# A graph layer on one core: a new order of the head, and reciprocal degrees spread over the partitions by DMA through DRAM

## The chip, the cores and the metric

The kernel runs on 1 core of one Trainium2 chip. The metric is device time in microseconds. A core has TensorE (PE; its weight loads are listed apart as PEld), VectorE (DVE), ScalarE (ACT), GpSimd (POOL) and SyncE (SP). In this kernel SP issues nearly all DMAs, in program order, from one queue.

## What is computed

Two mean-aggregating graph layers over 3125 nodes and 53125 edges sorted by destination, a residual and a row normalisation:

```
def sage_conv(x, edge_index, Wl, bl, Wr):
    msg = x[src]
    agg = segment_sum(msg, dst)
    cnt = segment_sum(ones, dst)
    agg = agg / maximum(cnt, 1.0)[:, None]
    return agg @ Wl.T + bl + x @ Wr.T
h = relu(sage_conv(x, edges, W1l, b1l, W1r))      # 256 -> 512
out = sage_conv(h, edges, W2l, b2l, W2r)          # 512 -> 256
y = layernorm(x + out)
```

## The kernel before

The nodes are cut into 7 strips: six of 500 nodes (4 tiles of 125) and one of 125. For each strip the kernel builds a count matrix in SBUF (how many edges go from each source to each destination of the strip), so that an aggregate is a product of TensorE with the node rows, which are split into a high and a low fp16 part (`parts`). The counts of a strip come from 25 windows (W): VectorE makes two one-hot tables for a batch of two windows (`hot_batch`, L758), TensorE multiplies them, ScalarE stores the result (L1057).

**The head** runs until the first strip is counted. `first_plan` is a hand-written list of pieces that TensorE and ScalarE follow in order: C counts rows to find where the edges of each pane begin (0: the first strip; 1: the other six), T turns a block of the weights, X and U make x @ W1r for strips 0 to 3 (X turns x, U multiplies), R turns the edges of a strip into slots, G sums degrees, M and P turn and spread the maximum of x from which VectorE finds a scale, S makes a high part on ScalarE, D and O check that the edges suit this method, and J is a branch on that check (`flag`). VectorE's order is written out by hand beside it (L863 to L909): `find_rows` and `find_edges` prepare the gathers of POOL, `max_piece` takes the maximum of one of four pieces of x, `take_scale` takes the scale, `low_part` makes a low part.

**The steps** 0 to 6 follow, one for each strip; `step_plan` gives the order for all engines. A (25 pieces, t = 0 to 24) is the aggregate; from step 1 on its first half of features is complete midway. F is VectorE's `take_sums` (L780), which multiplies the aggregate by the scale and by `inverse`, the reciprocal degrees of the strip, the same row on all 128 partitions. H (m, half) is the hidden layer; half 1 needs both F. Steps 0 to 3 have only half 1. Z is the second layer's products. The windows of the next strip are put between these pieces by planned time. G and R for the strip after next lie among the A pieces.

`inverse` is made by piece B, after A3 of each step: TensorE multiplies a column of `rdegree` (125 partitions by 4 tiles), broadcast to 128 columns, by the identity, into a PSUM bank, and ScalarE copies the bank (L1076). `rdegree` of strip s is made by VectorE in step s - 2 (`take_degree`, L739); of strips 0 and 1 in the head and early in step 0.

SP's `step` (L493) issues, in this order: in step 1 the spill of the first counts (`spill(1)`); after the residual rows of the step before are stored, the load of x rows (`load_xs`); in step 5, after the last window is stored, the load of the last x rows; in step 1, after the whole aggregate of step 1 is summed, the load of the second copy of the weights (2048 KB, L509); in step 6 the first loads of z; and then the stores of z and of the residual rows as they are made.

Of the kernel before, what the change touches and what calls it, by code (L numbers as in the profile page):

```python
# [5 lines left out]
def bass_sage_resnorm(nc: bass.Bass, x: bass.AP, src: bass.AP, dst: bass.AP, w1l: bass.AP, b1l: bass.AP,  # L6
# [15 lines left out]
    P = 128  # L22
    N, D = x.shape
# [48 lines left out]
    early_dram = nc.dram_tensor("counts_strips01", [2, P, ST * SB], fp16, kind="Internal").ap()  # L72
    z_dram = nc.dram_tensor("z_rows", [T, ST, D], fp32, kind="Internal").ap()
# [3 lines left out]
    with ctx:  # L77
# [163 lines left out]
        inverse_summed = sem("inverse_summed")  # L241
# [117 lines left out]
        def first_plan():  # L359

            plan = [("C", 0), ("C", 1), ("T", 0), ("T", 1), ("X", (0, 0)), ("X", (0, 1)), ("U", (0, 0)), ("U", (0, 1)),
# [3 lines left out]
            for s in range(1, HOIST):  # L365
                rest += [("X", (s, 0)), ("X", (s, 1))] + [("U", (s, m)) for m in range(HT)]
                if s == 1:
                    rest += [("T", 2), ("T", 3)]
            rest += [("T", k) for k in range(4, WBANKS)]
            after = {5: [("M", 0)], 7: [("P", 0)], 9: [("D", 0), ("S", 0)], 10: [("O", 0)], 12: [("J", 0), ("S", 1)],  # L370
                     14: [("S", 2)], 16: [("S", 3)], 18: [("S", 4)], len(rest) - 1: [("R", 1)]}
# [17 lines left out]
        def step_plan(s, build):  # L389
# [12 lines left out]
            for t in range(ST):  # L402
# [3 lines left out]
                if t == 3:  # L406
                    pieces.append(("B", 0, 0.8 * weight))
# [14 lines left out]
            total = sum(time for what, _, time in pieces if s < NFULL - 1 or what in "ABRG")  # L422
# [30 lines left out]
        def _(sp):  # L453
# [38 lines left out]

            def step(s, build):  # L493
                tiles, _ = tiles_of(s)
                if s == 1 and build:
                    sp.wait_ge(window_stored, 2 * WPS)
                    spill(1)
# [7 lines left out]
                if s == 1:  # L505
                    sp.wait_ge(early_out[1], 16)
                    sp.wait_ge(agg_summed, 2 * FT)
                    sp.wait_ge(w_stored, 16)
                    sp.dma_start(weights_later, wT_dram).then_inc(w_back, 16)  # L509
                if s == NFULL:  # L510
                    prefetch_z()
# [22 lines left out]
            with sp.If(slow > 0):  # L534
# [8 lines left out]
                load_xs(0)  # L543
                spill(0)
# [3 lines left out]
            with sp.Else():  # L548
                load_xs(0)
                store_weights()  # L550
# [99 lines left out]
        def _(dve):  # L650
# [118 lines left out]
            def take_sums(s, k):  # L769
# [3 lines left out]
                if k == 0:  # L773
                    dve.wait_ge(inverse_ready, s + 1)
# [97 lines left out]
            find_rows(1, NG, 2)  # L872
            max_piece(0)
            max_piece(1)
            dve.wait_ge(tables_ready, 3)
# [13 lines left out]
            take_scale(0)  # L889
            dve.wait_ge(ends_summed, 1)  # L890
# [5 lines left out]
            hot_batch(0, 7)  # L896
# [3 lines left out]
            def finish_first():  # L900
                hot_batch(0, 8)
                join_rows(1)
                for i in range(9, batches_in(0)):
                    hot_batch(0, i)
                for c in range(NSPLIT):
                    dve.wait_ge(high_ready, c + 1)
                    low_part(x_in[0:T, c * XC:(c + 1) * XC, :], c * XC, XC, 0)
                    if c == 1:
                        take_slots(1)  # L909
# [113 lines left out]
        def _(act):  # L1023
# [41 lines left out]
            def step(s, build):  # L1065
# [3 lines left out]
                for what, n in step_plan(s, build):  # L1069
                    if what == "W":  # L1070
                        store_window(s + 1, n)
                    elif what == "B":
                        act.wait_ge(inverse_summed, s + 1)
                        if s:
                            act.wait_ge(agg_ready, s * FT)
                        A.copy(inverse[:, 0:cols], bank[DEG][:, 0:cols]).then_inc(inverse_ready, 1)  # L1076
# [82 lines left out]
        def _(pe):  # L1159
# [60 lines left out]
            def sum_degrees(g):  # L1220
# [4 lines left out]
                else:  # L1225
                    pe.wait_ge(degree_read, g)
                    pe.wait_ge(inverse_ready, max(g - 1, 1))
# [36 lines left out]
            def step(s, build):  # L1264
# [7 lines left out]
                for what, n in step_plan(s, build):  # L1272
# [6 lines left out]
                    elif what == "B":  # L1279
                        pe.wait_ge(rdegree_ready, 1 + NG if not build else min(s + 2, NG) if s else 1)  # L1280
                        if s:
                            pe.wait_ge(inverse_ready, s)
                        for i in range(tiles):
                            c = s * TPS + i
                            ins = mm(bank[DEG][:, i * T:(i + 1) * T], rdegree[0:T, c:c + 1].broadcast_to([T, P]),
                                     ident[0:T, 0:T])
                        ins.then_inc(inverse_summed, 1)
# [196 lines left out]
```

## Time and profile before

| | |
|---|---|
| median of 3 runs | 549.82 us (548.61 to 549.87) |
| the profiled execution's own time | 547.29 us |
| its span | 545.4 us, 6743 instructions |
| TensorE busy | 512.0 us (94%) |
| VectorE busy | 236.1 us (43%) |
| ScalarE busy | 170.6 us (31%) |
| GpSimd busy | 48.4 us (9%) |
| granted TensorE clock, mean | 0.986 |

The span runs from the first to the last recorded instruction; the time holds 1.9 us around it. Busy shares are means over stages: the head, 0 to 80 us of this execution, is much less filled by TensorE than what follows. In a timeline a line is a run of like instructions: its start, its length, and in brackets the idle time before it with what ended it. Lengths of neighbouring TensorE lines overlap a little.

### The profile page before, as it was taken

How to read it: one execution, taken by the hardware profiler on the slowest of the kernel's cores; microseconds unless marked ns; L12 is line 12 of the kernel's file. 1: busy time of each engine (PE TensorE's matmuls, PEld its weight loads, DVE VectorE, ACT ScalarE, POOL GpSimd, SP SyncE). 2: the span in 40 equal slices, each digit the busy share in tenths (PEclk: the TensorE clock that was granted, in tenths of full speed). 3: DMA queues.
4: the chain of work that ended last, by engine and by line, in shares of the span. 5: the costliest groups of instructions: out<-in, count | busy, mean ns of one | idle time of the engine just before them, and what ended most of it. 6: DMA issues, size and time to landing. Idle time of an engine off the chain costs nothing.

```text
span 545.4 us, 6743 instructions
## 1 busy us (share of the span) xinstructions
PE 512.0 (94%) x2630; PEld 291.8 (53%) x2630; DVE 236.1 (43%) x541; ACT 170.6 (31%) x319; POOL 48.4 (9%) x40
## 2 busy tenths in 40 slices
PE   2967688999999999999999999999999999999995
PEld 2634354545554554455455544544965666666663
DVE  4663268654465565364544424100143163323232
ACT  1345472342334334322533342311223031111111
POOL 5601102000210220040001000010000000000000
PEclk9997799999999999999999999999999999999999
DMA  6670218002731300130021001200538722111211
GB/s 156 115 180 8 51 58 340 0 11 67 280 136 38 103 1 0 29 93 1 9 67 38 0 11 45 60 11 9 142 80 302 306 81 80 47 52 44 56 42 34
DMA packets 23710, 43.44 MB, mean 80 GB/s; under 512 B 3280, under 2 KB 20810, under 8 KB 22907
## 3 DMA queue, kind: packets, MB, share of 16 engines
q1 hardware_dynamic: 21723, 41.53, 25.2%
q0 software_dynamic: 896, 0.90, 0.7%
q10 hardware_dynamic: 1056, 0.53, 0.3%
q8 instruction: 23, 0.38, 0.3%
q14 instruction: 12, 0.10, 0.1%
HBM read 24.85 MB, written 18.10 MB: 79 GB/s over the span
## 4 chain that ended last, share of the span: by engine, by line
PE 88%; DVE 5%; ACT 2%; DMA 2%; issue 1%; SPq 0%; ACTq 0%; DVEq 0%
PE bank L1163 87%; DVE parts L765 2%; DVE work L758 1%; ACT parts L1050 1%; DMA work<-z_rows 1%; DMA counts<-in_dst 1%; DVE counts L853 1%; PE bank L1187 0%; DVE piece_max L696 0%; PE bank L1198 0%; ACT counts L1057 0%; ACT counts L1043 0%; PE bank L1323 0%; ACT work L1154 0%; ACT counts L1047 0%
## 5 line engine op out<-in xcount | busy, mean ns | idle before, releaser
L1163 PE MATMUL bank<-counts 128*128 128x500 f32 (+4 forms) x450 | 192.3, 561 | 3.8 <-ACT counts L1043 3.6
L758 DVE TENSOR_TENSOR work<-work 128x1024 f16<-128x1024 f16 (+4 forms) x164 | 105.0, 686 | 106.6 <-PE bank L1163 106.5
L1163 PE MATMUL bank<-counts,parts 125*128 125x500 f16 (+1 forms) x700 | 145.7, 351 | 1.4 <-ACT counts L1057 1.4
L1163 PE MATMUL bank<-parts,counts 125*125 125x512 f16 x625 | 135.5, 379 | 1.0 <-DVE parts L765 1.0
L1057 ACT CAST counts<-bank 128x500 f16<-128x500 f32 (+1 forms) x157 | 90.0, 577 | 116.8 <-PE bank L1163 116.8
L1163 PEld LDWEIGHTS bank<-parts,counts 125*125 125x125 f16 x625 | 85.1, 136 | 51.1 <-DVE parts L765 1.9
L1163 PEld LDWEIGHTS bank<-counts 128*128 128x128 f32 (+2 forms) x450 | 77.4, 192 | 57.6 <-issue 50.0
L1163 PEld LDWEIGHTS bank<-counts,parts 125*128 125x128 f16 x700 | 61.5, 97 | 55.2 <-issue 2.9
L1163 PEld LDWEIGHTS bank<-work 128*128 128x128 f16 x625 | 49.0, 100 | 59.8 <-issue 41.7
L1163 PE MATMUL bank<-work 128*128 128x125 f16 x625 | 62.5, 223 | 4.3 <-DVE work L758 2.1
L988 DVE SCALAR_TENSOR_TENSOR work<-bank,udegree,work 125x256 f32<-125x256 f32 x25 | 12.1, 483 | 77.0 <-PE bank L1163 59.7
L1154 ACT ACTIVATE work<-work,deviation 125x256 f32<-125x256 f32 x25 | 15.0, 600 | 87.8 <-DVE deviation L1007 87.8
L799 DVE TENSOR_REDUCE zmax<-bank 125x1 f32<-125x256 f32 x25 | 10.6, 425 | 64.8 <-ACT counts L1101 64.8
L606 POOL DMA_INDIRECT work<-in_dst,chunk_index x7 | 11.3, 1611 | 175.6 <-DVE work L707 156.9
L624 POOL TENSOR_TENSOR xs<-xs,b_row 125x1024 f32<-125x1024 f32 x6 | 15.3, 2553 | 125.0 <-PE bank L1323 107.0
L1101 ACT COPY counts<-bank 125x256 f32<-125x256 f32 x25 | 9.3, 372 | 33.8 <-PE bank L1163 33.8
L1093 ACT ACTIVATE counts<-counts,b1T 128x500 f32<-128x500 f32 x16 | 11.4, 712 | 17.4 <-DVE counts L790 17.4
L780 DVE SCALAR_TENSOR_TENSOR counts<-bank,scale,inverse 128x500 f32<-128x500 f32 (+1 forms) x14 | 9.4, 679 | 16.0 <-PE bank L1163 16.0
L790 DVE TENSOR_TENSOR counts<-bank,counts 128x500 f32<-128x500 f32 x16 | 10.9, 679 | 11.0 <-PE bank L1163 10.3
L1047 ACT COPY counts<-bank 128x500 f32<-128x500 f32 x16 | 9.2, 577 | 18.7 <-PE bank L1163 18.7
L1163 PE MATMUL bank<-ones,counts 128*100 128x1 f16 x49 | 4.5, 225 | 10.2 <-DVE counts L853 10.2
L1093 ACT ACTIVATE counts<-bank,b1T 128x500 f32<-128x500 f32 (+1 forms) x12 | 6.9, 573 | 20.9 <-PE bank L1163 20.9
(105 smaller groups left out, 219.4 us busy)
## 6 DMA issues: line engine op xcount, KB each, us to landing
counts_strips<-counts SPq DMA_DIRECT2D x2, 3125.0 KB, 13.8
counts<-counts_strips SPq DMA_DIRECT2D x1, 6250.0 KB, 19.6
z_rows<-counts SPq DMA_DIRECT2D x25, 120.0 KB
work<-z_rows SPq DMA_DIRECT2D x5, 600.0 KB
work<-residual_rows SPq DMA_DIRECT2D x25, 120.0 KB
out_dram<-work SPq DMA_DIRECT2D x25, 120.0 KB
xs<-in_x SPq DMA_DIRECT2D x6, 480.0 KB
residual_rows<-xs SPq DMA_DIRECT2D x5, 480.0 KB
```

Of the source, the lines that this page charges most:

```text
L606: G.indirect_dma_start(to, None, ap.rearrange("(e o) -> e o", o=1), bass.IndirectOffsetOnAxis(index, 0)).then_inc(landed, 16)
L624: G.tensor_tensor(here, here, b2, ALU.add).then_inc(b2_added, 1)
L758: return V.tensor_tensor(hot[:, at % 2, 0:pairs, :, 0:r], each, mine, ALU.is_equal)
L765: return V.scalar_tensor_tensor(out=parts[0:T, t0:t0 + n, D:2 * D], in0=value, scalar=scale[0:T, which:which + 1], in1=parts[0:T, t0:t0 + ...
L780: V.scalar_tensor_tensor(out=aggT[:, k, 0:cols], in0=bank[AGG[k]][:, 0:cols], scalar=scale[:, 2:3], in1=inverse[:, 0:cols], op0=ALU.mult, ...
L790: V.tensor_tensor(hT[:, m, :], bank[HID[m % 2]][:, 0:SB], early_x[s][:, m, :], ALU.add)\
L799: largest = V.tensor_reduce(zmax[0:T, s * TPS + n:s * TPS + n + 1], b[0:T, 0:D], AX.X, ALU.max, apply_absolute_value=True)
L988: V.scalar_tensor_tensor(out=row, in0=b[0:T, 0:D], scalar=per_node, in1=row, op0=ALU.mult, op1=ALU.add).then_inc(high_joined, 1)
L1057: A.copy(to, bank[BUILT[at % 2]][:, 0:n * KEYS].rearrange("p (u t d) -> p t u d", t=ST, d=PANE))\
L1093: A.activation(hT[:, m, 0:cols], hT[:, m, 0:cols] if early else bank[HID[m % 2]][:, 0:cols], ACT.Relu, bias=b1T[:, m:m + 1]).then_inc(h_re ...
L1154: A.activation(y[0:T, n, :], y[0:T, n, :], ACT.Identity, scale=deviation[0:T, n, 1:2], bias=deviation[0:T, n, 2:3]).then_inc(normed, 1)
L1163: return M.matmul(o, a, b, start=start, stop=stop)
```

## The change

The order of the head: C 1 moves from second place to behind U (0, 0); in the rest of the list M, P, S, D, O and J move two to three places later. VectorE takes the first two maxima before it finds the rows of strips 1 to 6, makes hot batches 7 and 8 each one place earlier (8 now ahead of the flag), and mixes the low parts with the last hot batches.

Piece B goes: its products on TensorE, its copy on ScalarE, its waits, and its planned time. In its place SP stores the strip's reciprocal degrees to DRAM (500 elements of 4 bytes, from 125 partitions by 4) and loads them back to all 128 partitions (128 rows of 2000 bytes). In a step the store is issued first of all; the load comes after everything that SP does in the step ahead of the z stores, the load of the weights of step 1 and of the last x rows of step 5 included. In step 6 it stands ahead of the first loads of z.

```diff
-            plan = [("C", 0), ("C", 1), ("T", 0), ("T", 1), ("X", (0, 0)), ("X", (0, 1)), ("U", (0, 0)), ("U", (0, 1)),
+            plan = [("C", 0), ("T", 0), ("T", 1), ("X", (0, 0)), ("X", (0, 1)), ("U", (0, 0)), ("C", 1), ("U", (0, 1)),
...
-            after = {5: [("M", 0)], 7: [("P", 0)], 9: [("D", 0), ("S", 0)], 10: [("O", 0)], 12: [("J", 0), ("S", 1)],
-                     14: [("S", 2)], 16: [("S", 3)], 18: [("S", 4)], len(rest) - 1: [("R", 1)]}
+            after = {8: [("M", 0)], 10: [("P", 0)], 11: [("S", 0)], 12: [("D", 0)], 13: [("O", 0), ("S", 1)],
+                     15: [("J", 0), ("S", 2)], 17: [("S", 3)], 19: [("S", 4)], len(rest) - 1: [("R", 1)]}
...
-                if t == 3:
-                    pieces.append(("B", 0, 0.8 * weight))
...
+            def store_inverse(s, build):
+                tiles, cols = tiles_of(s)
+                sp.wait_ge(rdegree_ready, s + 1 if build else 1 + NG)
+                sp.dma_start(inverse_dram[s * SB:s * SB + cols].rearrange("(i p) -> p i", p=T),
+                             rdegree[0:T, s * TPS:s * TPS + tiles], allow_slow_non_contiguous=True)\
+                    .then_inc(inverse_stored, 16)
+
+            def load_inverse(s):
+                _, cols = tiles_of(s)
+                sp.wait_ge(inverse_stored, 16 * (s + 1))
+                if s:
+                    sp.wait_ge(agg_ready, s * FT)
+                sp.dma_start(inverse[:, 0:cols], inverse_dram[s * SB:s * SB + cols].partition_broadcast(P))\
+                    .then_inc(inverse_ready, 16)
+
             def step(s, build):
                 tiles, _ = tiles_of(s)
+                if s:
+                    store_inverse(s, build)
                 if s == 1 and build:
                     sp.wait_ge(window_stored, 2 * WPS)
                     spill(1)
...
                     sp.dma_start(weights_later, wT_dram).then_inc(w_back, 16)
+                if s:
+                    load_inverse(s)
                 if s == NFULL:
                     prefetch_z()
...
                 load_xs(0)
+                store_inverse(0, True)
+                load_inverse(0)
                 store_weights()
...
-                    dve.wait_ge(inverse_ready, s + 1)
+                    dve.wait_ge(inverse_ready, 16 * (s + 1))
...
-            find_rows(1, NG, 2)
             max_piece(0)
             max_piece(1)
+            find_rows(1, NG, 2)
...
             take_scale(0)
+            hot_batch(0, 7)
             dve.wait_ge(ends_summed, 1)
...
-            hot_batch(0, 7)
+            hot_batch(0, 8)
             dve.wait_ge(odd_summed, 1)
...
             def finish_first():
-                hot_batch(0, 8)
                 join_rows(1)
-                for i in range(9, batches_in(0)):
-                    hot_batch(0, i)
                 for c in range(NSPLIT):
+                    if 9 + c < batches_in(0):
+                        hot_batch(0, 9 + c)
+                    if c == 4:
+                        take_slots(1)
                     dve.wait_ge(high_ready, c + 1)
                     low_part(x_in[0:T, c * XC:(c + 1) * XC, :], c * XC, XC, 0)
-                    if c == 1:
-                        take_slots(1)
...
-                    elif what == "B":
-                        act.wait_ge(inverse_summed, s + 1)
-                        if s:
-                            act.wait_ge(agg_ready, s * FT)
-                        A.copy(inverse[:, 0:cols], bank[DEG][:, 0:cols]).then_inc(inverse_ready, 1)
...
-                    pe.wait_ge(inverse_ready, max(g - 1, 1))
...
-                    elif what == "B":
-                        pe.wait_ge(rdegree_ready, 1 + NG if not build else min(s + 2, NG) if s else 1)
-                        if s:
-                            pe.wait_ge(inverse_ready, s)
-                        for i in range(tiles):
-                            c = s * TPS + i
-                            ins = mm(bank[DEG][:, i * T:(i + 1) * T], rdegree[0:T, c:c + 1].broadcast_to([T, P]),
-                                     ident[0:T, 0:T])
-                        ins.then_inc(inverse_summed, 1)
```

## Rows read from the trace of the kernel before

**Rows 1.** Timeline of TensorE, 0 to 112 us: start, length, work, idle before, releaser

```profile
10.96 3.77 PE L1163 MATMUL bank<-ones,counts 128*100 128x1 f16 x42 [2.71 <-DVE counts L853]
...
40.10 0.27 PE L1249 MATMUL bank<-ident,amax 128*1 128x128 f32 x1 [3.64 <-DVE degree L736]
...
43.38 0.38 PE L1163 MATMUL bank<-srow,ones 1*128 1x1 f32 x2 [1.65 <-DVE srow L672]
...
46.30 0.47 PE L1163 MATMUL bank<-counts,ident 100*100 100x7 f32 x2 [1.10 <-DVE scale L678]
...
47.54 3.64 PE L1163 MATMUL bank<-counts 128*128 128x500 f32 x4
...
53.79 1.89 PE L1163 MATMUL bank<-counts 128*128 128x500 f32 x4
57.75 0.39 PE L1163 MATMUL bank<-work 128*128 128x125 f16 x4 [2.06 <-issue]
...
65.20 3.27 PE L1163 MATMUL bank<-counts 128*128 128x500 f32 x4 [2.12 <-ACT counts L1043]
...
86.52 0.41 PE L1163 MATMUL bank<-work 128*128 128x125 f16 x4 [2.12 <-DVE work L758]
```

**Rows 2.** Busy time by stretch: us, PE, PEld, DVE, ACT, POOL, granted clock, DMA

```profile
46.00:48.00 2.00, 1.70 (x9) 1.66 (x10) 0.97 (x7) 1.74 (x3) 0.00 (x0) 0.50 0.00 0
```

**Rows 3.** Timeline of VectorE, in the head and in step 1

```profile
35.96 2.28 DVE L696 TENSOR_REDUCE piece_max<-counts 125x1 f32<-125x2048 f32 x1
...
80.80 4.47 DVE L765 SCALAR_TENSOR_TENSOR parts<-counts,scale,parts 125x1280 f16<-125x1280 f32 x3
...
152.31 0.73 DVE L780 SCALAR_TENSOR_TENSOR counts<-bank,scale,inverse 128x500 f32<-128x500 f32 x1
152.96 1.27 DVE L758 TENSOR_TENSOR work<-work 128x1024 f16<-128x1024 f16 x2
```

**Rows 4.** Timeline of ScalarE in the head, behind the branch

```profile
59.69 1.36 ACT L1050 ACTIVATE parts<-counts,scale 125x1280 f16<-125x1280 f32 x1 [3.39 <-issue]
```

**Rows 5.** DMA issues and queues (last near gather: its own window): KB, us to landing

```profile
counts<-in_dst,counts POOLq DMA_INDIRECT x1, 9.8
...
counts<-weights_transposed SPq DMA_DIRECT2D x1, 2048.0 KB, 7.6
...
counts<-in_L_gnn_W1l SPq DMA_DIRECT2D x1, 512.0 KB, 14.1
...
b1T<-in_L_gnn_b1l ACTq DMA_DIRECT2D x1, 2.0 KB, 4.6
...
q10 hardware_dynamic: 1056, 0.53, 0.3%
```

**Rows 6.** Timeline of TensorE: piece B of step 1 and the window behind it

```profile
135.65 1.05 PE L1163 MATMUL bank<-ident,rdegree 125*128 125x125 f32 x8
136.54 0.40 PE L1163 MATMUL bank<-work 128*128 128x125 f16 x4
```

**Rows 7.** Timeline of SP's issues, steps 1, 5 and 6

```profile
134.36 0.84 SPq L487 DMA_DIRECT2D counts_strips<-counts  x1
137.93 1.70 SPq L459 DMA_DIRECT2D xs<-in_x  x2
157.76 0.35 SPq L509 DMA_DIRECT2D counts<-weights_transposed  x1
...
361.29 0.68 SPq L459 DMA_DIRECT2D work<-in_x  x2
...
386.66 0.67 SPq L457 DMA_DIRECT2D residual_rows<-xs  x2
```

**Rows 8.** Timeline of GpSimd: it waits for the x rows of step 1

```profile
148.96 2.89 POOL L624 TENSOR_TENSOR xs<-xs,b_row 125x1024 f32<-125x1024 f32 x1 [10.22 <-DMA xs<-in_x]
```

**Rows 9.** Timelines: TensorE from H of step 5, VectorE's last F

```profile
361.61 23.91 PE L1163 MATMUL bank<-counts 128*128 128x500 f32 x64
...
391.68 0.35 DVE L780 SCALAR_TENSOR_TENSOR counts<-bank,scale,inverse 128x125 f32<-128x125 f32 x1 [2.68 <-PE bank L1163]
```

More of the change, by code:

```diff
@@ L72, in bass_sage_resnorm @@
     early_dram = nc.dram_tensor("counts_strips01", [2, P, ST * SB], fp16, kind="Internal").ap()
+    inverse_dram = nc.dram_tensor("inverse_degrees", [N], fp32, kind="Internal").ap()
     z_dram = nc.dram_tensor("z_rows", [T, ST, D], fp32, kind="Internal").ap()
@@ L240, in bass_sage_resnorm @@
         rdegree_ready = sem("rdegree_ready")
-        inverse_summed = sem("inverse_summed")
+        inverse_stored = sem("inverse_stored")
         inverse_ready = sem("inverse_ready")
@@ L421, in step_plan @@
             built = windows_in(s + 1) if build else 0
-            total = sum(time for what, _, time in pieces if s < NFULL - 1 or what in "ABRG")
+            total = sum(time for what, _, time in pieces if s < NFULL - 1 or what in "ARG")
             lead = 2.0
@@ L543, in _ @@
                 load_xs(0)
+                store_inverse(0, False)
+                load_inverse(0)
                 spill(0)
@@ L549, in _ @@
                 load_xs(0)
+                store_inverse(0, True)
+                load_inverse(0)
                 store_weights()
```

## The prediction

> **What bounds the kernel now.** I read the chain of work that ended last first: it is TensorE almost throughout, so from step 0 to the end a microsecond of TensorE is a microsecond of the time, and work taken from another engine is worth nothing unless TensorE waits for it. The timeline of TensorE then shows where it is not full. In the head it stands idle before C1, M, P and D, behind the branch, before U of strip 3, and once more in step 0 [rows 1]. To each of these belongs a releaser: VectorE five times, instruction fetch once ("issue"), ScalarE once. The windows show the second price of idling: after the idle stretch at 36 to 46 us the granted clock is 0.50, the 1.2 GHz level [rows 2], and one U takes 3.64 us where another takes 1.89 [rows 1]. In steps 1 to 6 the timeline has no idle stretch. Last I read SP's issues with what landed when, because the change makes VectorE wait for SP.
>
> **The head.** Both edits move work; none is taken away.
>
> 1. *C1 behind U(0,0).* TensorE idles 2.71 us before C1 [rows 1] until VectorE has made its 42 operands. T, X and U(0,0) need only C0, weights and x; they fill that time, and C1 runs without a wait. Gain 2.7. Price on the other side: POOL's gathers for strips 1 to 6 follow C1 and start about 3.6 us later (rival C).
> 2. *M, P, S, D, O, J later.* The idle times 3.64, 1.65 and 1.10 before M, P and D, 6.4 in all [rows 1], arise because TensorE reaches M while VectorE is still busy with the fourth maximum, which ends at 38.24 [rows 3], and then gets each next hot batch late. With M behind X(2,0), TensorE first does W6 to W8, T2, T3 and X. By my walk through the new order, everything being 2.7 earlier, it arrives at M when the degrees are ready (37.2). What stays: T2 now comes at 33.7, before its weights have landed (issued at 21.3, 14.1 to landing [rows 5]: 35.4), 1.7 us, and W10 waits 0.4 for hot batch 5. Net idle saved: 6.4 - 2.1 = 4.3. Without that idle stretch the clock should hold, which gives back 1.75 for one U (3.64 against 1.89) and about 1 for the half-speed work around it: 2.8. Gain 7.1.
> 3. *Behind the branch.* The fetch stays: 2.06 us on TensorE [rows 1], 3.39 and some on ScalarE [rows 4]. ScalarE still comes back late, so the 2.12 idle before U of strip 3 becomes about 2.0 before W18. Before, two stretches at half speed followed these two idles (U takes 3.27 at 65.20); in the new order the first is hidden, since TensorE waits for ScalarE anyway. Gain about 2.1, with 1.6 of uncertainty for the clock.
> 4. *Low parts.* Before, VectorE does all five after its last hot batch, the last three of them 4.47 us long from 80.80 [rows 3], and TensorE waits 2.12 in step 0 for a window's tables [rows 1]. Spread over the head they meet VectorE's idle time. Gain 2.1.
>
> Head: 2.7 + 7.1 + 2.1 + 2.1 = 14.0.
>
> **Piece B.** It costs TensorE 136.54 - 135.65 = 0.89 us [rows 6], on the chain, six times, and about 0.28 in the short step 6: 5.6 us gained. ScalarE's copy is off the chain: nothing. The other waits on `inverse_ready` are never last.
>
> **The DMAs in its place.** What matters is when `inverse` arrives for F. Store: 500 packets of 4 bytes. The bias load is of this kind (512 elements) and lands in 4.6 us [rows 5]. Queue 10 held nearly nothing but it and one weight load, and its 1056 packets took 0.3% of 16 engines' span, 26 us; even if the 512 small ones took all of it, one costs 0.05 us. Load: 250 KB. The trace has none like it alone. Below it stands 0.95, an eighth of the 7.6 in which the 2048 KB of weights land [rows 5], were none of that fixed; above it the 4.6 of the bias load. That takes 4.6 with 2 KB, so most of a small DMA's time is fixed, and I take 3.3, nearer to it.
>
> - *Step 0*: asked for in the head, needed some 45 us later. Nothing.
> - *Steps 2 to 4*: the store goes out when the step begins; F needs the row 16 to 18 us later (in step 1 the places are 134.36 and 152.31 [rows 3, 7]). A store of 5, a load of 3.3 and the x load's issue between them make about 10: hidden.
> - *Step 1*: here the wait is moved. The load stands behind SP's wait for the whole aggregate, and behind the 2048 KB of weights, which go out at 157.76 [rows 7]. That this queue works in order, the trace shows: the x rows of step 1, issued from 137.93 behind a spill issued at 134.36 [rows 7], reach POOL only at 148.96 [rows 8], 11 us later. So the weights land at 165.4 and `inverse` at most the eighth, 0.95, behind them; I take 166.0. Before, the first F ran at 152.31, in the middle of A [rows 3]. Now VectorE stands at it, and behind it in program order are a hot batch, a degree, a hot batch and the second F: 0.73 + 1.27 + 1.27 + 0.73 [rows 3] and an estimated 0.4 for the degree's two short instructions, 4.4. No window is planned between A24 and H here, and the tables that A's windows need are made ahead, so TensorE ends A and stops. The second F ends at 170.4; TensorE's second half of H(0,1) would have begun at 158.4. Loss 12.0. So long an idle drops the clock as in the head; the half-speed stretch costs about 2.2 (1.75 for a U). Loss 14.2. Bounds: 8 where the load overtakes the weights, 16 where the clock stays down as long as from 46 to 52.
> - *Step 5*: the load stands behind the last window and the last x rows, issued from 361.29 for 0.68 [rows 7]: it goes out at 362.0, lands at 365.3, F ends at 366.05. TensorE begins H at 361.61 [rows 9]; its first half, the x part, covers 1.75; H(0,1) should begin at 363.35. Loss 2.7, with some chance of the clock 2.9 (2 to 5).
> - *Step 6*: the residual store is issued from 386.66 for 0.67 [rows 7], the inverse store behind it, landing at about 389.95, the load at 393.25, F at 393.6. Before, the second F ended at 392.0 [rows 9], and with B gone H would start 0.3 earlier still. Loss 2.0 (0.5 to 3). The z loads behind it are late by 3 us and needed some 10 us later: nothing.
>
> **Sum.** Gains 14.0 + 5.6 = 19.6; losses 14.2 + 2.9 + 2.0 = 19.1. Net -0.5. Against the profiled execution's 547.29 (span 545.4 and 1.9 around it): 546.8. The median of the runs is 2.5 above that execution, so 549.3. It comes out of two large sums that nearly cancel; each may be off by 2 or 3. Within 0.3%, 1.6 us, a measurement of this kernel can't tell two times apart.
>
> **Rivals.**
>
> - *A, the forecast*: the head pays and step 1 eats it. 549.3, its own range 547 to 551.5. Chance 0.40.
> - *B, the load isn't held up by the weights*: it goes out at 158.2, lands at 161.5, the second F ends at 165.9; loss 7.5 and 1.7 of clock instead of 14.2. 544.3. Against it speak the x rows of step 1. Chance 0.12.
> - *C, slower: the near gathers land late.* VectorE needs them at 35.6 to find the other edges, before the degrees, M and hot batch 5. The last of them took 9.8 us [rows 5], amid the large loads; issued at 25.4 it lands at 35.2, with 0.4 to spare. I bound its lateness by the 3 us or so that the gathers start later, and each microsecond goes straight into TensorE's wait at M and W10, with the clock's 1.75 behind it. 552.4, at most 554. It decides from a landing at 36 on. Chance 0.22.
> - *D, the head pays more*: the waits that I left in it (T2's 1.7, the 2.0 behind the branch with its clock) don't come. 545.8. For it: the weights' landing under load is only known from the old order. Chance 0.20.
> - *E, the store is slow, and F waits in steps 2 to 4 too.* All 500 packets on one DMA engine at 0.05 are 25 us, 12 us too late in each step: 585. From two engines on it is in time. Chance 0.03 (and 0.03 for what I have not seen). The Trainium skill (DMA: Bandwidth & Descriptors, "Why a DMA increments its semaphore by 16 and not by 1") says that the number of engines is the largest up to 16 that divides both sides' slowest dimension; for 125 that gives 5, an estimate that no run here shows, and by it the store takes 100 packets an engine and the sum stays as it is.
>
> **How the numbers follow.** The likeliest case is A, so 549.3. B and D reach down to 543.5 with A's error on them, C up to 553.6; outside is E and the edge of the others, 2 in 10. Faster by over 0.3%: D, B and a fifth of A, 0.40. Within: 0.28, most of A. Slower: 0.32, C, E and the rest of A.
>
> **What would show it.** Right: TensorE idle for 11 to 13 us in step 1 ahead of the second half of H(0,1), released by VectorE's L780, the load of `inverse` landing within 1 us of the weights; step 0 beginning at 67 to 69 us instead of 80; no idle before C1; a 2 to 3 us idle in step 5. Wrong: a load that lands ahead of the weights (B), VectorE waiting for the gathers at L686 (C), a granted clock of 0.50 in a stretch where I have it at full, or F waiting in steps 2 to 4 (E).

## The result, and the profile after

The changed kernel takes 567.15 us (median of 4 runs, 565.45 to 568.16) where the kernel before takes 549.64: 1.0319 times as long, interval 1.0289 to 1.0349. The forecast was 549.3 with a range to 553.6: wrong, and on the far side. The profiled execution after took 565.45 (span 563.6); before it was 547.29 (545.4). So 18.2 us of span have to be found.

The page of the kernel after: busy time, clock and chain.

```profile
PE 511.1 (91%) x2580; PEld 286.7 (51%) x2580; DVE 232.4 (41%) x541; ACT 167.1 (30%) x312; POOL 48.6 (9%) x40
...
PEclk9999999999779999999999999989889999999998
...
PE 78%; DMA 11%; DVE 4%; issue 4%; ACT 2%; SPq 1%; POOL 0%; DVEq 0%
```

TensorE did a little less work in a longer span. The dips of the clock (slices 11 and 12, 27, 29 and 30 of 14.1 us each) say where to look: at 150 us, near 370, and from 395 on. On the chain DMAs now hold 11%.

A table by stage says it outright. Starts are read off TensorE's timelines, as the first A of each step; a stage is the difference of two starts. The right three columns are experiments told below.

| us | before | after | new head alone | all DMAs early | the same, old windows |
|---|---|---|---|---|---|
| head | 79.96 | 70.13 | 71.86 | 71.74 | 69.78 |
| step 0 | 52.31 | 49.89 | 50.02 | 49.90 | 49.13 |
| step 1 | 49.37 | 62.29 | 49.37 | 49.06 | 48.47 |
| step 2 | 49.36 | 49.06 | 49.36 | 49.06 | 48.47 |
| step 3 | 49.39 | 49.06 | 49.39 | 49.07 | 48.50 |
| step 4 | 56.86 | 58.44 | 56.86 | 56.00 | 55.96 |
| step 5 | 48.11 | 54.01 | 48.11 | 47.22 | 47.22 |
| step 6 and end | 160.04 | 170.72 | 160.43 | 160.95 | 161.27 |
| span | 545.4 | 563.6 | 535.4 | 533.0 | 528.8 |

The head pays and step 1 loses, as forecast. Steps 4, 5 and 6 lose 18.2 where 2.8 were expected. The timeline of TensorE after, its idle stretches from step 1 on:

```profile
154.12 2.04 PE L1180 MATMUL bank<-counts 128*128 128x500 f32 x2 [9.59 <-DVE counts L802]
157.41 2.03 PE L1180 MATMUL bank<-counts 128*128 128x500 f32 x2 [1.25 <-DVE counts L802]
...
295.17 0.65 PE L1330 MATMUL bank<-ident,xs 125*128 125x125 f32 x4 [2.22 <-DMA xs<-in_x]
...
353.06 0.65 PE L1330 MATMUL bank<-ident,xs 125*128 125x125 f32 x4 [2.32 <-DMA xs<-in_x]
...
369.19 23.85 PE L1180 MATMUL bank<-counts 128*128 128x500 f32 x60 [2.47 <-DVE counts L802]
...
408.22 9.22 PE L1180 MATMUL bank<-counts 128*128 128x125 f32 x44 [8.83 <-DVE counts L802]
```

Four of the six are H waiting for F (L802 is the L780 of before). The two at L1330 are of another kind: in steps 4 and 5 TensorE turns the step's x rows among the A pieces, and those rows come late. Behind the long ones the granted clock is at its lower level, 1.2 GHz, in step 1 and in step 6 (windows: us, PE, PEld, DVE, ACT, POOL, granted clock, DMA share):

```profile
156.00:158.00 2.00, 0.75 (x2) 0.50 (x2) 1.35 (x3) 0.00 (x0) 0.00 (x0) 0.50 0.00 0
...
410.00:412.00 2.00, 2.00 (x11) 2.00 (x10) 0.00 (x0) 0.37 (x1) 0.00 (x0) 0.50 0.70 172
```

What is late is read from SP's issues. Steps 1, 2 and 6 after:

```profile
144.61 0.35 SPq L525 DMA_DIRECT2D counts<-weights_transposed  x1
145.07 0.37 SPq L504 DMA_DIRECT2D inverse<-inverse_degrees  x1
...
184.40 0.89 SPq L495 DMA_DIRECT2D inverse_degrees<-rdegree  x1
187.70 0.77 SPq L458 DMA_DIRECT2D xs<-in_x  x2
193.31 0.35 SPq L504 DMA_DIRECT2D inverse<-inverse_degrees  x1
...
394.18 0.66 SPq L456 DMA_DIRECT2D residual_rows<-xs  x2
394.89 0.33 SPq L495 DMA_DIRECT2D inverse_degrees<-rdegree  x1
401.84 0.34 SPq L504 DMA_DIRECT2D inverse<-inverse_degrees  x1
```

SP issues the load (L504) as soon as the store (L495) has landed. From store to load it takes 8.9 us in step 2 and 6.95 in step 6, where 125 elements are stored. Part of the 8.9 is a wait behind the residual rows issued 0.7 us ahead: by the DMA records the last packet of the store is through at 187.9, and 5.4 us pass from there to the load. GpSimd, which reads the x rows issued between them, gets them 10 us after their issue, at 197.67; in the kernel before the same issue stands at 186.56 and GpSimd starts at 191.47, 4.9 behind it (first line before, second after).

```profile
191.47 2.90 POOL L624 TENSOR_TENSOR xs<-xs,b_row 125x1024 f32<-125x1024 f32 x1 [3.37 <-DMA xs<-in_x]
...
197.67 2.35 POOL L646 TENSOR_TENSOR xs<-xs,b_row 125x1024 f32<-125x1024 f32 x1 [8.88 <-DMA xs<-in_x]
```

Even the gathers that GpSimd issues into a queue of its own at that time are held up. Their landing times, 184 to 196 us, before:

```profile
work<-in_dst,chunk_index POOLq DMA_INDIRECT x1, 5.0
work<-in_src,chunk_index POOLq DMA_INDIRECT x1, 4.5
```

and after:

```profile
work<-in_dst,chunk_index POOLq DMA_INDIRECT x1, 8.2
work<-in_src,chunk_index POOLq DMA_INDIRECT x1, 10.0
```

The packets of all queues together slow down while the store is on its way. The first line is before, 187.5 to 190.7 us, in which the x rows come in; the second is after, 187.7 to 193.3, from the issue of the x rows to the load, when the store has landed: fewer packets in a longer time.

```profile
DMA packets 602, 0.61 MB, mean 192 GB/s; under 512 B 62, under 2 KB 582, under 8 KB 602
...
DMA packets 196, 0.16 MB, mean 28 GB/s; under 512 B 73, under 2 KB 186, under 8 KB 196
```

### The profile page after: what moved, and what is told of

Its sections match the earlier page's. It is cut to its first block, busy times and chain, and to the rows that moved or that the text cites. A ratio compares the mean times of both kernels' runs of the same rounds, so it can differ in the third digit from the quotient of the medians.

```text
span 563.6 us, 6644 instructions
## 1 busy us (share of the span) xinstructions
PE 511.1 (91%) x2580; PEld 286.7 (51%) x2580; DVE 232.4 (41%) x541; ACT 167.1 (30%) x312; POOL 48.6 (9%) x40
## 4 chain that ended last, share of the span: by engine, by line
PE 78%; DMA 11%; DVE 4%; issue 4%; ACT 2%; SPq 1%; POOL 0%; DVEq 0%
PE bank L1180 77%; DMA xs<-in_x 3%; DMA counts<-in_x 3%; DMA residual_rows<-xs 1%; DVE work L780 1%; DMA inverse_degrees<-rdegree 1%; DMA inverse<-inverse_degrees 1%; DVE counts L802 1%; DMA counts<-in_dst,counts 1%; DMA counts<-in_dst 1%; ACT parts L1072 0%; DMA work<-in_src,chunk_index 0%; ACT counts L1079 0%; DVE piece_max L718 0%; PE bank L1330 0%
## 5 line engine op out<-in xcount | busy, mean ns | idle before, releaser
L1180 PE MATMUL bank<-counts 128*128 128x500 f32 (+3 forms) x450 | 198.6, 575 | 25.3 <-DVE counts L802 23.8
L780 DVE TENSOR_TENSOR work<-work 128x1024 f16<-128x1024 f16 (+4 forms) x164 | 104.5, 684 | 91.3 <-PE bank L1180 91.3
L1180 PEld LDWEIGHTS bank<-counts 128*128 128x128 f32 (+1 forms) x450 | 80.4, 202 | 82.4 <-issue 50.3
L1010 DVE SCALAR_TENSOR_TENSOR work<-bank,udegree,work 125x256 f32<-125x256 f32 x25 | 12.1, 483 | 77.0 <-PE bank L1180 58.4
L802 DVE SCALAR_TENSOR_TENSOR counts<-bank,scale,inverse 128x500 f32<-128x500 f32 (+1 forms) x14 | 9.2, 677 | 43.6 <-issue 29.3
L646 POOL TENSOR_TENSOR xs<-xs,b_row 125x1024 f32<-125x1024 f32 x6 | 14.1, 2354 | 138.4 <-PE bank L1330 101.8
L1013 DVE SCALAR_TENSOR_TENSOR work<-bank,udegree,work 125x256 f32<-125x256 f32 x25 | 12.1, 484 | 0.9
```

Of the source, the lines that this page charges most:

```text
L646: G.tensor_tensor(here, here, b2, ALU.add).then_inc(b2_added, 1)
L780: return V.tensor_tensor(hot[:, at % 2, 0:pairs, :, 0:r], each, mine, ALU.is_equal)
L802: V.scalar_tensor_tensor(out=aggT[:, k, 0:cols], in0=bank[AGG[k]][:, 0:cols], scalar=scale[:, 2:3], in1=inverse[:, 0:cols], op0=ALU.mult, ...
L1010: V.scalar_tensor_tensor(out=row, in0=b[0:T, 0:D], scalar=per_node, in1=row, op0=ALU.mult, op1=ALU.add).then_inc(high_joined, 1)
L1013: V.scalar_tensor_tensor(out=row, in0=b[0:T, D:2 * D], scalar=per_node, in1=row, op0=ALU.mult, op1=ALU.add).then_inc(bank_read, 1)
L1180: return M.matmul(o, a, b, start=start, stop=stop)
```

## The experiments

The theory after this reading: the head's order is good, the place of step 1's load costs what was forecast, and the rest is the **store**, whose 4-byte elements take far longer than assumed and hold up what is issued behind them. Rivals: the loss is the load behind large DMAs; it is the number of DMA engines that take part in the store; it is the number of elements.

**The head alone.** The kernel before with every head edit, piece B kept:

```diff
+            plan = [("C", 0), ("T", 0), ("T", 1), ("X", (0, 0)), ("X", (0, 1)), ("U", (0, 0)), ("C", 1), ("U", (0, 1)),
...
                     pieces.append(("B", 0, 0.8 * weight))
```

> The new order of the head with piece B kept as it was. In the profile of the changed kernel step 0 ends its aggregate 12.25 us earlier than before, 0.89 of that by the missing piece B. If the whole loss comes from the DMAs, this kernel keeps 11.4 us: about 538. Rival: the new order costs something later (clock, windows), then it stays above 543.

Measured 536.97 us, 0.9776 (0.9755 to 0.9797). Steps 1 to 5 are those of before to 0.01 us. So the new head by itself gains 12.5 by the medians, and the loss comes with the DMAs that replace B.

**The DMAs alone.** The kernel after with the old head:

```diff
-            plan = [("C", 0), ("T", 0), ("T", 1), ("X", (0, 0)), ("X", (0, 1)), ("U", (0, 0)), ("C", 1), ("U", (0, 1)),
+            plan = [("C", 0), ("C", 1), ("T", 0), ("T", 1), ("X", (0, 0)), ("X", (0, 1)), ("U", (0, 0)), ("U", (0, 1)),
...
```

> The old order of the head with the reciprocal degrees by DMA. If the two halves simply add, 567.2 + 11.4 = 578 to 579. Rival: part of the DMA's loss is there only because the head is earlier; then clearly below 576.

Measured 584.81 (three executions, 580.74 to 586.94; a fourth, left out of the comparison, took 591.60), 1.0612 (1.0563 to 1.0660): 34 slower by that ratio, where 30 would add up with the head's 12.5 to the kernel after. Part of the surplus is in steps 4 and 5, 61.13 and 56.61: the x waits are 3.24 and 3.08 here. They differ from run to run, and behind the 3.24 the granted clock falls to 0.50 for 2 us, as it does in the kernel of the last section's rows.

**All DMAs early.** Each strip's store and load one step ahead: store behind the x rows of the step before, load first in its step.

```diff
                 if s:
-                    store_inverse(s, build)
+                    load_inverse(s)
+                else:
+                    store_inverse(1, build)
...
                     load_xs(s)
+                    store_inverse(s + 1, build)
...
-                if s:
-                    load_inverse(s)
```

> Both halves of the change, but each strip's store goes out one step ahead, behind the x load, and the load is the first DMA of its step; same transfers, other places in SP's order. If place is the whole cause, no F waits, B's 5.6 us come in: 549.6 - 11.4 - 5.6 = 532 to 533. Rival: the transfers themselves disturb (x rows late behind the store, slow queue): 537 or more, and TensorE still waits for x rows in steps 4 and 5.

Measured 533.40, 0.9712 (0.9695 to 0.9728). Every wait named above is gone but 1.09 us in step 6; F makes TensorE wait 1.03 in step 0 and 0.33 in steps 1 to 3. It isn't the exchange of TensorE's products for a DMA that costs, but when the DMA runs and what stands behind it. It gains only 3.6 on the new head, though, where B was priced at 5.6; the old windows, below, take that up.

**Step 1's load early, and ahead of the weights.** Two kernels:

```diff
                     load_xs(s)
+                if s == 1:
+                    load_inverse(1)
...
```

> Only the load of step 1 is moved, from behind the weights to right behind the x load of that step. The traces put step 1's loss at 13.8 us (TensorE's lead over before goes from 13.2 to -0.7, with the windows equal). If that is the wait, 567.2 - 13.8 = 553.4. Rival: the clock or the late windows of the same stretch hold part of it, then 556 to 560.

```diff
+                    load_inverse(s)
                     sp.dma_start(weights_later, wT_dram).then_inc(w_back, 16)
...
```

> The changed kernel with step 1's load issued just ahead of the weights instead of just behind them, still behind the wait for the whole aggregate. If the queue works in order, the 8.2 us from issue to landing become 3 to 5 and TensorE's first idle in step 1 falls from 9.6 to 5 to 6; the second one, 1.25 behind VectorE's hot batches, stays. Rival: the load's own latency is what takes long; then it stays near 9.6.

The first brings step 1 from 62.29 to 53.0, not back to 49: its load, behind the spill and x rows, lands in 9.4 us, and the second F still stops TensorE for 2.64. Its time is 566.22 (559.25 to 566.86), 1.0272 (1.0201 to 1.0343): by the profiled execution the 9.3 gained are gone in step 3 (0.7), steps 4 and 5 (6.7), with x waits of 3.36 and 3.04, step 6 (1.1, with 10.13 idle) and the head (1.5). One of its four executions is 7 us shorter than the others; no trace shows which of these waits it lacks. The second has 571.43 in one run (x waits 3.05 and 3.14, 9.89 idle in step 6), but its step 1 is 3.5 shorter than after: the load lands in 5.1 where it lands in 8.2 behind the weights, and TensorE waits 6.07 where it waits 9.59. So the load does stand behind the weights, as the forecast had it against its rival B.

**Step 6's store early.** It is issued in step 5, behind that step's load:

```diff
-                if s:
+                if 0 < s < NFULL:
                     store_inverse(s, build)
...
+                if s == NFULL - 1:
+                    store_inverse(NFULL, build)
```

> The changed kernel with only the store of step 6 moved, to the end of step 5's DMAs, about 28 us earlier; the load of step 6 keeps its place. If the 8.8 us idle in step 6 is the store's 7 us and then a load of 5 to 6, the load now goes out at once and the idle falls to about 2, with the clock not dropping: stage from step 6 on 10 us shorter. Rival: SP's z loads or the residual store hold the load up as well; then 5 or more of the idle stay.

One run, 562.29. TensorE's timeline and SP's issue of the load in step 6:

```profile
407.37 2.86 PE L1182 MATMUL bank<-counts 128*128 128x125 f32 x23 [1.49 <-DVE counts L804]
```

```profile
401.45 0.34 SPq L504 DMA_DIRECT2D inverse<-inverse_degrees  x1
```

The idle falls from 8.83 to 1.49, and step 6 and the end from 170.72 to 161.02: the place of the store is 9.7 us of the loss, 7.3 of waiting and the rest the clock, for the 44 products of H behind the idle take 6.88 here and 9.22 after. The whole time falls by only 4.9, because the x waits of steps 4 and 5 are 3.13 and 2.97 in this execution.

**More engines for the store.** 112 partitions and 13 in two DMAs:

```diff
+                for a, b in ((0, 112), (112, T)):
+                    sp.dma_start(to[a:b], rdegree[a:b, s * TPS:s * TPS + tiles], allow_slow_non_contiguous=True)\
...
```

> The changed kernel with each store cut in two, 112 partitions and 13, same 4-byte packets. In the changed kernel SP waits 8 to 10 us from the issue of a store of 500 elements to its landing, and x rows queued behind it come 4 to 5 us later than before. If that is because few DMA engines carry all the packets, more of them now share them: the 500 elements land in 5 to 6, TensorE no longer waits for x rows (2.2 and 2.3 in steps 4 and 5), 567 becomes about 558. Rival: a 4-byte write to DRAM is acknowledged late however few there are on an engine: landing stays at 7 or more, the time within 2 of 567.

Measured 576.84, 1.0477 (1.0441 to 1.0512): slower still. In step 2 it takes 11.3 us from the store's first issue to the load's. Cutting the store this way is no remedy; whether it brought more engines in is taken up with the prediction's price of the store, in the next section.

**The store in runs.** Each partition's four reciprocals as one run of 16 bytes, which puts the reciprocals of a strip in another order; number of bytes, place and queue stay:

```diff
-                sp.dma_start(inverse_dram[s * SB:s * SB + cols].rearrange("(i p) -> p i", p=T),
+                sp.dma_start(inverse_dram[s * SB:s * SB + cols].rearrange("(p i) -> p i", p=T),
...
```

> The changed kernel with each store as 125 runs of 16 bytes in place of 500 of 4 bytes; the reciprocal degrees then stand in DRAM in another order, so the aggregates are scaled by other nodes' degrees, all else is as it was. If the number of packets sets the landing, it falls from 8 to 10 us to about 5 and the waits for x rows go: about 558. In step 6 nothing changes (125 runs of one element either way), so its wait of 8.8 stays. Rival: the acknowledgement of small writes, not their number: 565 to 569.

Measured 561.52, 1.0209 (1.0175 to 1.0243). SP's issues in step 2, and in step 6, where a partition has only one element and nothing changes:

```profile
185.01 0.89 SPq L495 DMA_DIRECT2D inverse_degrees<-rdegree  x1
187.88 0.77 SPq L458 DMA_DIRECT2D xs<-in_x  x2
188.74 0.35 SPq L504 DMA_DIRECT2D inverse<-inverse_degrees  x1
...
390.97 0.34 SPq L495 DMA_DIRECT2D inverse_degrees<-rdegree  x1
398.58 0.34 SPq L504 DMA_DIRECT2D inverse<-inverse_degrees  x1
```

The store of step 2 has landed within 3.7 us, as the load goes out right behind the issue of the x rows; both x waits of steps 4 and 5 vanish (56.00 and 51.92), the gathers are back at 5.6 and 6.1, and the 9.26 idle of step 6 stays. That ties the late x rows to the 4-byte form of the store. It isn't a remedy as it stands: whoever reads the reciprocals would have to take them in the new order, which no run here does.

**The store by itself.** In the kernel with the new head alone, small stores on a quiet queue, SP waiting for each, so that the distance of two issues is what one takes. `packed` is written at neighbouring 4-byte places, `spaced` with each element in a 64-byte cell of its own:

```diff
+                    done(sp.dma_start(columns(0, 4), rdegree[0:T, 0:4], allow_slow_non_contiguous=True))
+                    sp.wait_ge(probe, landed[0])
...
+                    done(sp.dma_start(spaced(3, 4), rdegree[0:T, 0:4], allow_slow_non_contiguous=True))
+                    sp.wait_ge(probe, landed[0])
```

> The kernel with only the new head, and DMAs added on SP's queue that nothing needs, each waited for by SP alone in the quiet of steps 2 to 4: stores of 500 x 4 bytes packed, 125 x 4 bytes packed, 125 x 16 bytes; of 500 x 4 and 125 x 4 bytes each in a 64-byte cell of its own, of one element; of 125 x 64 bytes, 448 x 4 bytes from 112 partitions; each time a 250 KB broadcast load at the end. If the number of packets sets a store's landing: about 8, 3, 3 and the spaced ones like the packed. If several 4-byte writes to one small stretch of DRAM wait for each other: the spaced ones land in 3 to 4, the packed 125 x 4 in 6 to 7. If any 4-byte write is acknowledged late: one element takes 6 as well. The load alone: 3.0 to 3.3.

SP's issues; in order 500 packed, 125 packed, 125 runs of 16 bytes; 500 spaced, 125 spaced, a single one; 125 runs of 64 bytes, 448 packed from 112 partitions; a load (`inverse_probe`) ends each set.

```profile
181.00 0.26 SPq L544 DMA_DIRECT2D packed<-rdegree  x1
187.33 0.27 SPq L546 DMA_DIRECT2D packed<-rdegree  x1
193.20 0.26 SPq L548 DMA_DIRECT2D packed<-rdegree  x1
194.65 0.34 SPq L562 DMA_DIRECT2D inverse_probe<-packed  x1
...
230.71 0.26 SPq L551 DMA_DIRECT2D spaced<-rdegree  x1
233.08 0.27 SPq L553 DMA_DIRECT2D spaced<-rdegree  x1
234.53 0.22 SPq L555 DMA_DIRECT2D packed<-rdegree  x1
235.57 0.34 SPq L562 DMA_DIRECT2D inverse_probe<-packed  x1
...
279.58 0.27 SPq L558 DMA_DIRECT2D packed<-rdegree  x1
281.09 0.32 SPq L560 DMA_DIRECT2D packed<-rdegree  x1
288.00 0.34 SPq L562 DMA_DIRECT2D inverse_probe<-packed  x1
```

500 packed elements take 6.3 us, 125 take 5.9, almost the same. In cells of their own 500 take 2.4 and 125 take 1.45, and one element 1.04. So neither the number of elements nor their size of 4 bytes is enough: slow are 4-byte elements side by side in DRAM. Runs of 16 bytes lie side by side too, four to every 64 bytes, and take 1.45; so being neighbours isn't enough either, and where between 4 and 16 bytes the cost goes no run shows. 448 from 112 partitions take 6.9. Each figure is one store in one execution.

The DMA records show where the time goes. First line: the packets from 181.0 to 182.5 us, those of the 500 packed; second: from there to SP's next issue.

```profile
q1 hardware_dynamic: 505, 0.00, 18.8%
...
DMA packets 0, 0.00 MB, mean 0 GB/s; under 512 B 0, under 2 KB 0, under 8 KB 0
```

All packets are through 1.5 us after the issue, and the 4.8 us that make the store slow come behind the last of them. The 500 spaced ones have the same 505 packets and the same 18.8%, and land 0.9 behind them.

**The old windows.** All DMAs early, and the 0.8 that B had in the step's plan kept as an entry on which no engine acts:

```diff
+                if t == 3:
+                    pieces.append(("B", 0, 0.8 * weight))
...
+            total = sum(time for what, _, time in pieces if s < NFULL - 1 or what in "ABRG")
```

> The version with all stores and loads early, but piece B kept in the plan as an empty piece of the same planned time, so that the windows stand where they stood before. Without B the plan moves the last window of A behind H and the batch ahead of F one A piece later; in the early version TensorE then waits 1.03 in step 0 and 0.33 in steps 1 to 3 at H, and a step gains 0.3 where B cost 0.89. If that is the cause, the waits go back to 0.3 and 0: 533.4 - 2 = 531 to 532. Rival: the 0.3 is what B really cost on TensorE; then 533.4 stays.

Measured 530.82, 0.9682 (0.9657 to 0.9707): the fastest here, ahead of both kernels; its interval touches that of all DMAs early, so the stages decide. Steps 1 to 3 are 0.6 shorter than with all DMAs early and 0.9 shorter than with B. Without B's planned time the plan puts window 11 one A piece later and, from step 1 on, window 12 behind the first piece of H; VectorE then makes a hot batch later and after it the second F, for which TensorE waits 1.03 in step 0 and 0.33 in steps 1 to 3.

**Parts of the head.** First C1 and the two maxima alone, moved in the kernel before; then the whole head without the spreading of hot batches and low parts:

```diff
+            plan = [("C", 0), ("T", 0), ("T", 1), ("X", (0, 0)), ("X", (0, 1)), ("U", (0, 0)), ("C", 1), ("U", (0, 1)),
...
             max_piece(1)
+            find_rows(1, NG, 2)
```

> The kernel before with only C1 moved behind U(0,0), with its find_rows behind the first two maxima; M, P and the others stay in their old places, piece B stays. If the term of the prediction holds alone, 2.7 less: 546.8. Rival: the time saved is given back at M, where TensorE waits for the fourth maximum anyway: nothing, 549.5.

Against the kernel with the whole new head:

```diff
+                for i in range(9, batches_in(0)):
+                    hot_batch(0, i)
                 for c in range(NSPLIT):
-                    if 9 + c < batches_in(0):
-                        hot_batch(0, 9 + c)
```

> The kernel with the whole new head and piece B, but with the low parts back behind the last hot batches. If they are worth the 2.1 of the prediction, 537.0 + 2.1 = 539.1, with TensorE waiting about 2.1 for a window's tables in step 0. Rival: the other changes of the head have already given VectorE the time; then 537.

The first: 548.45, 0.9999 (0.9971 to 1.0026), no gain. TensorE's timeline shows the 2.71 before C1 gone and M waiting 5.47 where it waited 3.64 [rows 1]; the second line stands in step 0:

```profile
38.98 0.37 PE L1249 MATMUL bank<-ident,amax 128*1 128x128 f32 x1 [5.47 <-DVE degree L736]
...
86.66 3.51 PE L1163 MATMUL bank<-counts,parts 125*128 125x500 f16 x8
```

That second line is a note on the kernel before. Both kernels idle in step 0 for a window's tables, 2.12 us before [rows 1] and 2.11 here. In the profiled execution before, the granted clock stayed at 1.00 and the eight A products behind it took 1.85; here it fell to 0.50, they took 3.51, and step 0 took 53.97 for 52.31. The kernel with the DMAs alone shows the same drop. So the profiled execution before, 2.35 us under its median, is a favourable one, and the head's gain comes out smaller in the stage table than in the medians.

The second: 537.08, 0.9802 (0.9769 to 0.9835), the same as the whole head. 1.29 of the wait in step 0 is back and step 0 itself is 1.5 longer (51.48 against 50.02), but it began 2.2 us sooner; starts of step 0 in kernels with the new head lie between 69.6 and 72.4, so by the whole time what the low parts are worth stays unresolved below 2 us.

## Why the prediction was wrong

Stage by stage, each forecast with B's part in it (0.89, 0.28 in step 6), change of the stage in us:

| stage | forecast | measured | off by |
|---|---|---|---|
| head and step 0, up to its H | -14.9 | -12.2 | 2.7 |
| step 1 | +13.3 | +12.9 | -0.4 |
| steps 2 and 3 | -1.8 | -0.6 | 1.2 |
| step 4 | -0.9 | +1.6 | 2.5 |
| step 5 | +2.0 | +5.9 | 3.9 |
| step 6 and end | +1.7 | +10.7 | 9.0 |

- **C1 and M.** The waits went as the walk had them: T2 1.28, M 0.54, W10 0.34 where 2.1 were left in, nothing before C1, P and D. But M comes at 38.74 and not at 37.2: the step took "everything being 2.7 earlier", and VectorE's degrees came only 1.4 earlier (39.80 before, 38.44 after). For the same reason "Gain 2.7" for C1 alone is wrong as a separate term: TensorE gets to M earlier, and the degrees for which it waits there aren't ready. C1 is worth something only together with the later M. VectorE reads the near gathers at 36.99 without a wait, so rival C isn't the cause.
- **Behind the branch.** Here the head fell short. The wait behind the branch was taken over at 2.06; it is 3.49 after, and U behind it runs at half speed (3.22). One wait for ScalarE of 1.13 follows, where about 2.0 was forecast; that of 1.34 ahead of step 0 isn't new, it was 1.35. Part of the 2.7 in the table is the favourable execution before, told above, and 0.8 is what piece B gave back in step 0. Why the wait behind the branch grew stays open; in the kernels with the new head it lies between 2.99 and 4.82.

```profile
54.19 0.40 PE L1180 MATMUL bank<-work 128*128 128x125 f16 x4 [3.49 <-issue]
54.42 3.22 PE L1180 MATMUL bank<-counts 128*128 128x500 f32 x4
...
66.36 0.39 PE L1180 MATMUL bank<-work 128*128 128x125 f16 x4 [1.13 <-ACT counts L1079]
```

- **Piece B.** The 0.89 is right: with the old windows each step is 0.9 shorter. That its 0.8 in the plan also placed the windows wasn't seen, and in steps 0 to 3 most of it went back into the wait for the second F.
- **Step 1.** Right, in mechanism and in size. The load is issued 0.46 behind the weights and lands in 8.2; TensorE idles 9.59 + 1.25 = 10.8 (12.0 forecast), with about 2.2 of half speed. The idle lies ahead of both halves of H(0,1), because the hot batches stand between the two F, as named:

```profile
153.33 0.74 DVE L802 SCALAR_TENSOR_TENSOR counts<-bank,scale,inverse 128x500 f32<-128x500 f32 x1 [15.39 <-issue]
153.98 1.27 DVE L780 TENSOR_TENSOR work<-work 128x1024 f16<-128x1024 f16 x2
...
156.62 0.73 DVE L802 SCALAR_TENSOR_TENSOR counts<-bank,scale,inverse 128x500 f32<-128x500 f32 x1
```

- **Steps 4 and 5, the x rows.** "A store of 5, a load of 3.3 and the x load's issue between them make about 10: hidden." For F that just held: the store took 8 to 10, the load 5.0 to 7.5 behind other DMAs, and TensorE waited 0.3 for F in steps 2 and 3, for the windows' reason. In step 3 of three other runs it waited 0.76 to 1.04 (the DMAs alone, step 1's load early, step 6's store early). What failed is the count of those who wait. The prediction looked for who needs `inverse`, and not for who stands behind the store: the x rows, which TensorE itself needs in steps 4 and 5. That is 2.22 and 2.32 us, 4.5 in all, for which the sum had nothing. When the store is written in runs they go.
- **Step 5, F.** 2.47 idle where 2.7 was forecast; the load, with only 125 KB of x rows issued ahead of it, lands in 3.0 (3.3 taken). The clock's share was too small: behind it 2 us at 0.50 and 2 at 0.68, about 1.7, for which 0.2 stood.
- **Step 6: the step that failed worst.** "The inverse store behind it, landing at about 389.95, the load at 393.25": 2.6 from issue to landing for the store, without a source, where steps 2 to 4 count 5. It took 6.95, the load 5.9 and not 3.3, and behind 8.83 of idle the granted clock was 0.50 for over 4 us: 44 products of H in 9.22 us, and in 6.88 where it held. Store 4.3 too cheap, load 2.6, clock 2.3: 9.2, of which the table finds 9.0. The load took 5.4 with the store out of its way as well; why it takes longer here than in step 5, with a quarter of the bytes, stays open.

The points on steps 4, 5 (x rows) and 6 rest on one number, the price of the store. For steps 2 to 4 it was taken from the bias load, 512 elements of 4 bytes landing in 4.6 [rows 5]: like it in count and size, but a load, which writes to 128 partitions of SBUF and not side by side in DRAM. Rival E had asked whether the store is slow and sought the answer in the engines; what was left out was that it could be moderately slow and hurt its neighbours on the queue. The prediction's sentence on the count of engines in the Trainium skill (DMA: Bandwidth & Descriptors, "Why a DMA increments its semaphore by 16 and not by 1"; 5 for 125 partitions, "the sum stays as it is") was no help. The records agree with that count, if each engine closes its part with one packet of its own: 505 packets for 500 elements and 130 for 125, so 5 more, and 464 for 448 from 112 partitions, so 16 more. But 16 took 6.9 us and 5 took 6.3; by that the number of engines isn't what costs.

## What to carry to other kernels

A DMA put into an ordered queue is priced for everyone who comes behind it, not only for whoever reads its result; list those first. Don't write neighbouring 4-byte elements from many partitions to DRAM on a path that matters: make each partition's part one run (16 bytes were enough here), if the reader can take that order, or do it a step ahead, when nothing urgent stands behind it. And when a piece goes from an order that a planner times, see what else its planned time was placing: in steps 1 to 3 dropping the entry cost 0.6 of the 0.9 that dropping the work gave.

## What the runs showed of the hardware

- 4-byte stores side by side in DRAM are slow: 125 packed elements 5.9 us, in cells of 64 bytes 1.45, as runs of 16 bytes 1.45. The time comes behind the last packet: for 500 packed 4.8 of 6.3 us. The Trainium skill (DMA: Bandwidth & Descriptors, "Specifications") says that a transfer under 512 bytes is done as a read, a change and a write back. Stores that share a piece of DRAM would then have to wait for each other, which fits; but by that rule alone the cells of 64 bytes and the runs of 16 would be slow as well, and they aren't. What the packing costs is shown here, its mechanism is not.
- Such a store holds up DMAs of other queues too: the gathers that GpSimd issues took 8.2 and 10.0 us beside it, 5.6 and 6.1 beside the store in runs, and a 16 KB packet of the instruction queue took 2.69 us beside the store of step 6, where those from 100 us on otherwise took 0.88 to 1.40. The Trainium skill (DMA: Bandwidth & Descriptors, "Back-pressure in remote DMA") says that stalled writes stall an engine's other queues, of transfers between cores; the late gathers are what that would give for a store to DRAM, but no run shows whether the same DMA engines carried both.
- An idle stretch of 2.22 us in step 4 after left the granted clock at 1.00: the next eight A products took 1.85. Behind one of 3.36 us at the same place, in the kernel with step 1's load early, it fell to 0.50 (the 1.2 GHz level), and eight took 2.74. That kernel's timeline and window:

```profile
289.18 0.65 PE L1332 MATMUL bank<-ident,xs 125*128 125x125 f32 x4 [3.36 <-DMA xs<-in_x]
289.66 2.74 PE L1182 MATMUL bank<-counts,parts 125*128 125x500 f16 x8
```

```profile
291.00:293.00 2.00, 2.00 (x9) 0.97 (x8) 0.14 (x1) 0.14 (x1) 0.00 (x0) 0.50 0.00 0
```

The wait is 1.1 us longer and step 4 2.8 (61.25 against 58.44). The length of the idle stretch alone doesn't decide: 2.11 us in step 0 dropped the clock where 2.12 didn't (the kernel with C1 alone, and before), and in the kernel with the head alone 3.35 behind the branch left it at 1.00, with U at 1.89, where 3.49 after dropped it:

```profile
57.27 0.40 PE L1163 MATMUL bank<-work 128*128 128x125 f16 x4 [3.35 <-issue]
```

Why the x rows landed sooner in some executions than in others stays open.
